# Cross-attention and routed FFN on one core: fixed regions per expert in the sorted copy, each batch scattered as it is routed

## The chip, the cores and the metric

One core of one Trainium2 chip. The metric is device time in microseconds (us) of one execution; the kernel before has a median of 1286.39 us over 3 runs (1283.93 to 1286.96).

## The reference, cut to what matters

```python
x = x + xattn(layernorm(x), W_qkv, W_o, ..., ctx, ctx, 54)   # 8 x 256 x 512, keep 54 of 256 scores
x = x + ffn(layernorm(x), gate_w, w13, w2, sw13, sw2)

# ffn, over 2048 tokens: 16 experts, 6 per token, and a shared one
scores = softmax(x @ gate_w.T)
topk_w, topk_ids = top_k(scores, 6);  topk_w /= topk_w.sum(-1) + 1e-20
for e in range(16):
    out += combine[:, e] * (silu(g_e) * u_e @ w2[e].T)    # g_e, u_e = split(x @ w13[e].T)
out += swiglu(x, sw13, sw2)                               # inner size 704, two sets of 352
```

## The kernel before, in words

**Attention stage.** A software pipeline over 8 batches of 256 tokens, iterations i = -2 to 9; each engine runs its own `iteration(i)` in an order written out by hand. TensorE (PE) does transposes, queries, scores, attention and projection. VectorE (DVE) finds the 54th largest score by rounds of max and match_replace, forms the low halves of split operands (line 954, `lo`) and the router's top 6. ScalarE (ACT) evicts the high halves and applies both layernorms (`norm_apply`, line 788). GpSimd (POOL) splits the context (lines 1422 to 1433) and takes the two roots of the layernorms (lines 1437 to 1439). SyncE (SP) loads the context, stores the normalized tokens (`store_xn2`, line 405) and fills the whole sorted copy with zeros, two DMAs of 2 MB an iteration (line 434). `xn2`, the normalized tokens of one batch, is one buffer: `ln2_apply` (line 799) waits until the batch before has been transposed and stored.

**Routing, after the last batch.** `ranks` (line 651) counts with matmuls over all 16 tiles how many earlier tokens chose each expert. DVE (lines 1282 to 1321) makes from it `idx`, six rows of the sorted copy for each token: the experts' blocks of 128 rows lie one behind the other, so no row is known before all counts are. POOL then scatters (line 1527): for each of 16 tiles of tokens it issues 6 indirect DMAs (line 1538) from a tile buffer `xb` that SP has loaded back from `xn2_dram`. SP loads the next tile into that buffer only when its scatter has landed (line 482).

**FFN stage.** `group` (line 674) goes over blocks of 128 tokens: first 16 tiles of tokens against the first half of the shared expert, then the sorted blocks (96 to 112) expert by expert, then 16 tiles against the second half. A block n does: transpose block n+1 (line 615), transpose the hidden values of n-1 (line 635), gate and up (line 625), down of n-1 (line 646). PE reads each block's weight slot from a table that DVE writes (lines 1330 to 1355). The first sorted block is loaded by SP (line 492) after all scatters have landed (line 489). The weights of expert 1 (line 486) are loaded before that wait. At the end POOL gathers each token's six rows (line 1583) by `idx`, and DVE adds them (line 1208). The buffers of the FFN stage lie in the same arena as those of attention: `hid` and `silu` are its last part.

```python
# POOL, lines 1537 to 1539: six scatters of one tile
for k in range(TOPK):
    pool.indirect_dma_start(sorted_dram[:, :], bass.IndirectOffsetOnAxis(idx_now[j // 2][:, j % 2, k:k + 1], 0),
                            xb[j], None).then_inc(scattered[j], 16)
```

## Time and profile before

| what | value |
|---|---|
| median of 3 runs | 1286.39 us (1283.93 to 1286.96) |
| span of the profiled execution (the page gives no other time of it) | 1288.6 us |
| PE busy | 1149.3 us, 89% |
| DVE / ACT / POOL busy | 610.8 / 301.8 / 524.5 us |
| HBM read / written | 115.51 / 95.42 MB |
| attention, up to the SiLU of shared tile 0 | 0 to 247.7 us |
| shared tiles 0 to 15 and the scatter | 247.7 to about 411 us |
| sorted blocks, then the second shared half with the gather | to about 1141 us, to 1288.6 us |

A timeline row has start, duration, engine, line and operation, and in brackets how long the engine stood idle before it and what ended that. A row of a line's own view has durations in ns (least, median, most) and the first and last start. "Landing" is the time from issue of a DMA until its data are there. Names of queues: SPq and POOLq are the sequencers of SP and POOL.

### The profile page before, as it was taken

What the parts mean: (1) busy time and instruction counts of PE and PEld (TensorE: products, weight loads), DVE (VectorE), ACT (ScalarE), POOL (GpSimd) and SP (SyncE); (2) the same over time, 40 slices, a digit from 0 to 9 for tenths busy, and PEclk for the clock granted to TensorE, in tenths of its full rate; (3) what the DMA queues carried; (4) which work ended last, traced back from release to release, by engine and by line L of the source; (5) the groups of instructions that cost most, each with busy time, mean ns of one, the idle gap of its engine ahead of it and who ended that gap; (6) DMA issues with size and microseconds to landing.
All of it is one profiled execution on the core that took longest, in us unless ns stands there. A gap on an engine that the chain in (4) does not pass through costs nothing.

```text
span 1288.6 us, 23745 instructions
## 1 busy us (share of the span) xinstructions
PE 1149.3 (89%) x6881; PEld 1064.6 (83%) x6882; DVE 610.8 (47%) x1372; ACT 301.8 (23%) x562; POOL 524.5 (41%) x379
## 2 busy tenths in 40 slices
PE   4799886878974999999999999999999999997882
PEld 4788785767864999999999999999999999996772
DVE  4789977474221333333333333333333333357775
ACT  3334522321110222221222222222222222221110
POOL 3442321057777444044304404414434040047775
PEclk9889988789996999999999999999999999999997
DMA  6877746236675442334244234424442422247776
GB/s 246 289 252 259 262 165 219 111 115 226 232 288 188 140 149 80 142 140 149 81 149 149 76 138 149 149 81 149 142 142 79 149 82 83 76 147 231 244 238 182
DMA packets 86420, 211.41 MB, mean 164 GB/s; under 512 B 10368, under 2 KB 10368, under 8 KB 83824
## 3 DMA queue, kind: packets, MB, share of 16 engines
q1 hardware_dynamic: 65504, 128.18, 28.7%
q0 software_dynamic: 20880, 82.79, 18.7%
q8 instruction: 18, 0.29, 0.1%
q14 instruction: 18, 0.15, 0.0%
HBM read 115.51 MB, written 95.42 MB: 164 GB/s over the span
## 4 chain that ended last, share of the span: by engine, by line
PE 57%; POOL 11%; issue 6%; DMA 3%; DVE 1%; POOLq 0%; DVEq 0%; SPq 0%
PE ps L625 33%; PE ps L646 18%; POOL sorted_dram L1538 7%; PE ps L615 4%; PE ps L635 3%; POOL raw L1583 2%; POOL x L1583 1%; DMA tab<-y_dram,idx_now 1%; POOL tab L1583 1%; DMA x<-y_dram,idx_now 1%; DVE acc L1208 1%; DMA raw<-y_dram,idx_now 1%; DMA sorted_dram<-arena,idx_now 0%; DMA arena<-sorted_dram 0%; POOL idx_now L1525 0%
## 5 line engine op out<-in xcount | busy, mean ns | idle before, releaser
L625 PE MATMUL ps<-slots,tail 128*128 (+1 forms) x3360 | 580.6, 328 | 0.0
L625 PEld LDWEIGHTS ps<-slots,tail 128*128 128x128 f32 x3360 | 544.1, 191 | 0.1
L646 PE MATMUL ps<-slots,tail 128*128 (+1 forms) x1260 | 312.6, 393 | 10.6 <-DVE tail L954 10.6
L646 PEld LDWEIGHTS ps<-slots,tail 128*128 128x128 f32 x1260 | 233.0, 189 | 53.0 <-issue 8.1
L1185 DVE TENSOR_TENSOR arena<-arena,ps 128x352 f32<-128x352 f32 x140 | 72.9, 520 | 359.8 <-ACT arena L834 359.7
L772 ACT ACTIVATE tail<-ps 128x512 fp32r<-128x512 f32 (+2 forms) x296 | 151.3, 557 | 372.5 <-PE ps L615 339.3
L954 DVE TENSOR_TENSOR tail<-ps,tail 128x512 fp32r<-128x512 f32 (+2 forms) x296 | 178.1, 637 | 85.9 <-ACT tail L772 85.6
L1504 POOL CAST slots<-raw 128x4352 fp32r<-128x4352 f32 x16 | 61.2, 3822 | 385.5 <-PE ps L646 379.1
L834 ACT ACTIVATE arena<-ps 128x352 f32<-128x352 f32 x140 | 65.2, 466 | 456.4 <-PE ps L625 456.4
L1506 POOL TENSOR_TENSOR slots<-raw,slots 128x4352 fp32r<-128x4352 f32 x16 | 153.3, 9583 | 1.4
L615 PE MATMUL ps<-ident,arena 128*128 128x128 f32 x560 | 86.5, 277 | 50.8 <-DMA arena<-xn_dram 25.9
L1196 DVE COPY arena<-ps 128x512 f32<-128x512 f32 x108 | 74.7, 691 | 120.2 <-PE ps L646 120.2
L615 PEld LDWEIGHTS ps<-ident,arena 128*128 128x128 f32 x560 | 68.7, 141 | 74.5 <-DMA arena<-xn_dram 33.6
L1538 POOL DMA_INDIRECT sorted_dram<-arena,idx_now x96 | 97.3, 1014 | 33.2 <-issue 27.6
L1583 POOL DMA_INDIRECT raw<-y_dram,idx_now x64 | 67.2, 1051 | 24.4 <-issue 15.8
L635 PE MATMUL ps<-ident,arena 128*128 128x128 f32 x420 | 70.2, 277 | 5.4 <-DVE arena L1185 5.4
L588 PE MATMUL ps<-slots,tail 128*128 128x512 f32 x192 | 53.2, 440 | 8.7 <-DVE tail L954 8.6
L1208 DVE SCALAR_TENSOR_TENSOR acc<-raw,wgt,acc 128x512 f32<-128x512 f32 (+1 forms) x64 | 47.8, 750 | 27.2 <-DMA raw<-y_dram,idx_now 26.2
L635 PEld LDWEIGHTS ps<-ident,arena 128*128 128x128 f32 x420 | 50.7, 142 | 7.4 <-DVE arena L1185 6.0
L588 PEld LDWEIGHTS ps<-slots,tail 128*128 128x128 f32 x192 | 40.8, 216 | 18.7 <-DVE tail L954 7.0
L558 PE MATMUL ps<-slots 128*128 128x256 f32 x384 | 49.2, 289 | 6.1 <-DVE slots L954 6.1
L558 PEld LDWEIGHTS ps<-slots 128*128 128x128 f32 x384 | 48.6, 198 | 7.1 <-issue 5.4
(141 smaller groups left out, 705.4 us busy)
## 6 DMA issues: line engine op xcount, KB each, us to landing
sorted_dram<-tab SPq DMA_DIRECT2D x14, 2048.0 KB, 11.8
arena<-sorted_dram SPq DMA_DIRECT2D x108, 256.0 KB, 2.7
y_dram<-arena SPq DMA_DIRECT2D x108, 256.0 KB, 2.0
raw<-w POOLq DMA_DIRECT2D x14, 1408.0 KB, 7.3
arena<-xn_dram SPq DMA_DIRECT2D x32, 256.0 KB, 3.1
raw<-w POOLq DMA_DIRECT2D x28, 256.0 KB, 7.6
acc<-x SPq DMA_DIRECT2D x8, 512.0 KB, 9.1
raw<-ctx_t SPq DMA_DIRECT2D x8, 512.0 KB, 4.9
```

Of the source, the lines that this page charges most:

```text
L558: mm = pe.matmul(ps_qo[:, j, :], w, a, start=n == 0, stop=n == len(prods) - 1)
L588: mm = pe.matmul(ps_y[t], o, w, start=n == 0, stop=n == len(prods) - 1)
L615: mm = pe.transpose(ps_bx[:, c, :], xb[j][:, c * P:(c + 1) * P], ident[:, :])
L625: mm = pe.matmul(bank, a[:, c, :], slots[:, bass.ds(off + at, INNER)], start=c == 0 and part == 0 and w == 0, stop=c == KC - 1 and part == 1)
L635: mm = pe.transpose(ps_ht[:, c, :], hid[:, c * P:(c + 1) * P], ident[:, :])
L646: mm = pe.matmul(ps_y[j % 2], a[:, c, :], slots[:, bass.ds(off + at, D)], start=c == 0 and part == 0 and w == 0, stop=c == HC - 1 and part ...
L772: act.activation(dst, src, ACT.Copy).then_inc(done, 1)
L954: dve.tensor_tensor(dst, src, f32(high), ALU.subtract).then_inc(done, 1)
L1196: dve.tensor_copy(ys[j % 2], ps_y[j % 2]).then_inc(y_taken, 1)
L1506: pool.tensor_tensor(slots[:, at + WSET:at + SLOT], raw[:, :], f32(slots[:, at:at + WSET]), ALU.subtract)\
L1538: pool.indirect_dma_start(sorted_dram[:, :], bass.IndirectOffsetOnAxis(idx_now[j // 2][:, j % 2, k:k + 1], 0), xb[j], None).then_inc(scatt ...
L1583: pool.indirect_dma_start(ring[i % RING], None, y_dram[:, :], bass.IndirectOffsetOnAxis(idx_now[j // 2][:, j % 2, k:k + 1], 0))\
```

## The change

In the sorted copy every expert gets a fixed region of 17 tiles (16 for all tokens and one for the pad), so a token's row is (expert's region + number of earlier tokens of that expert), known as soon as its own batch is routed. The counts are kept in `posbase` from batch to batch. After its router, each batch gets its ranks (PE), positions (DVE, four parts in the next iteration) and 12 scatters (POOL, six after the context split and six at the end of the iteration), straight from `xn2`, which now has three buffers, the third (batches 2 and 5) at the end of the arena, where `hid` and `silu` lie. POOL's loop scatters batches 0 to 4; batches 5, 6 and 7 follow `root2` of the last batch. Zeros are written only behind each expert's last row: 16 DMAs of 256 KB at a row read from a table, 3 more behind the last expert, and two of 2 MB in `y_dram`, all by SP after its last load of a shared tile. Blocks stay numbered as before; each gets its row in the sorted copy from a new table. The loops of the attention stage are unrolled.

```diff
@@ SyncE @@
-                    for half in range(2):
-                        sp.dma_start(sorted_v[:, bass.ds(i * 16 + (half * 8 + 16), 8), :],
-                                     zeros.unsqueeze(1).broadcast_to([P, 8, D])).then_inc(zero_filled, 16)
...
             with sp.Fori(1, TILES // UNROLL) as g:
                 for j in range(UNROLL):
                     n = g * UNROLL + j
-                    sp.wait_ge(scattered[j], g * (16 * TOPK))
-                    sp.nop(nofuse=True)
                     load_block(n, xn2_v, n, j)
+            sp.wait_ge(zeros_made, 1)
+            sp.wait_ge(pads_ready, 1)
+            for e in range(EXPERTS):
+                row = sp.value_load(pad_tab[0:1, e:e + 1], min_val=e * REGION, max_val=e * REGION + TOKENS)
+                sp.dma_start(sorted_dram[bass.ds(row, P), :], zeros).then_inc(padded, 16)
+            for half in range(2):
+                sp.dma_start(y_v[:, ROUTED - EXPERTS + half * 8:ROUTED - EXPERTS + half * 8 + 8, :],
+                             zeros.unsqueeze(1).broadcast_to([P, 8, D])).then_inc(padded, 16)
+            for m in range(1, UNROLL):
+                sp.dma_start(sorted_dram[bass.ds(row + m * P, P), :], zeros).then_inc(padded, 16)
             sp.wait_ge(w_ready, 1 + READY)
             sp.dma_start(raw[:, 0:W13], w13_v[:, 1, :]).then_inc(set2_in, 16)
             load_down(raw[:, W13:WSET], w2_v, 1, set2_in)
-            for j in range(UNROLL):
-                sp.wait_ge(scattered[j], 16 * TOPK * TILES // UNROLL)
+            def row_of(n):
+                return sp.value_load(row_tab[0:1, bass.ds(n, 1)], min_val=0, max_val=EXPERTS * REGION_TILES + UNROLL - 1)
+
+            def load_sorted(n, j):
+                row = row_of(n)
+                sp.wait_ge(bx_mm, n - UNROLL + 1)
+                sp.dma_start(xb[j], sorted_v[:, bass.ds(row, 1), :].rearrange("p o n -> p (o n)")).then_inc(xb_in[j], 16)
...
+            sp.wait_ge(tables_ready, 1)
+            sp.wait_ge(padded, 16 * (EXPERTS + UNROLL - 1 + 2))
+            for s in range(XN2S):
+                sp.wait_ge(scattered[s], 16 * TPB * TOPK * len(range(s, BATCH, XN2S)))
@@ TensorE @@
+            def ranks(b):
+                pe.wait_ge(sel_ready, b + 1)
+                pe.wait_ge(sc_taken, min(b + 4, BATCH))
+                if within(b - 1):
+                    pe.wait_ge(rank_taken, b)
+                pe.matmul(ps_rank[:, 0, :], upper[:, :], sel[:, 0, :], start=True, stop=True)
...
+                    mm = pe.matmul(ps_tot, ones[:, :], sel[:, t, :], start=t == 0, stop=t == TPB - 1)
...
-            ranks()
             gate_up(1, 1, 0)
             down(0, 0, 0)
+            ranks(BATCH - 1)
+            table_rows()
             group(0, start=2, static=0)
@@ ScalarE @@
             def ln2_apply(b):
-                if within(b - 1):
-                    act.wait_ge(x2_mm, b)
-                    act.wait_ge(xn2_stored, b * 16)
-                norm_apply(b, xn2, rstd2, shift2, ln2_rstd, xn2_ready)
+                if within(b - XN2S):
+                    act.wait_ge(x2_mm, b - XN2S + 1)
+                    act.wait_ge(xn2_stored, (b - XN2S + 1) * 16)
+                    act.wait_ge(scattered[b % XN2S], b // XN2S * (16 * TPB * TOPK))
+                norm_apply(b, xn2[b % XN2S], rstd2, shift2, ln2_rstd, xn2_ready)
...
+            act.wait_ge(scattered[XN2S - 1], 16 * TPB * TOPK * LAST_USES)
+            act.wait_ge(xn2_stored, 16 * (XN2S * LAST_USES))
             gate_silu(0)
@@ VectorE @@
+            def positions(b, part):
+                if part == 0:
+                    dve.wait_ge(rank_mm, b + 1)
+                    kstep.order()
+                    kstep.did(dve.tensor_tensor(posn[:, :, :], ps_rank, posbase[:, :].unsqueeze(1).broadcast_to([P, TPB, EXPERTS]),
+                                                ALU.add))
+                    kstep.did(dve.tensor_tensor_scan(run[:, :, :].rearrange("p t e -> p (t e)"),
...
+                elif part == 1:
+                    kstep.order()
+                    dve.tensor_tensor(posbase[:, :], posbase[:, :], ps_tot, ALU.add).then_inc(rank_taken, 1)
+                    kstep.did(dve.tensor_tensor(posn[:, :, :], posn[:, :, :], sel[:, :, :], ALU.mult))
+                    kstep.did(dve.tensor_tensor(chosen[:, :, :, :], run[:, :, :].unsqueeze(2).broadcast_to([P, TPB, TOPK, EXPERTS]),
...
+                elif part == 2:
...
+                    kstep.did(dve.tensor_tensor(picked[:, :, :, :], chosen[:, :, :, :],
...
+                    kstep.did(dve.tensor_tensor(weighed[:, :, :, :], chosen[:, :, :, :],
...
+                else:
...
+                        dve.tensor_reduce(idx[:, b * 2:b * 2 + 2, :], picked[:, :, :, :], AX.X, ALU.add).then_inc(idx_ready, 1)
+                    kstep.did(dve.tensor_reduce(wgt[:, b * 2:b * 2 + 2, :], weighed[:, :, :, :], AX.X, ALU.add))
...
+                if within(i - 3):
+                    positions(i - 3, 0)
+                    positions(i - 3, 1)
                 if within(i):
                     dve.wait_ge(sc_taken, i + 1)
                     first_round(i)
+                if within(i - 3):
+                    positions(i - 3, 2)
                 if within(i - 1):
                     lo(pt[1], ps_pt, pt[0], pt_hi, i, pt_lo)
...
+                if within(i - 3):
+                    positions(i - 3, 3)
...
+            dve.wait_ge(scattered[XN2S - 1], 16 * TPB * TOPK * LAST_USES)
+            dve.wait_ge(xn2_stored, 16 * (XN2S * LAST_USES))
             step.did(dve.memset(hid[:, INNER:HPAD], 0.0))
...
-            for k in range(TOPK):
-                step.did(dve.scalar_tensor_tensor(out=pick[:, :, :], in0=run[:, :, :], scalar=float(k + 1), in1=comb[:, :, :],
-                                                  op0=ALU.is_equal, op1=ALU.mult))
...
+            for half in range(2):
...
+                step.did(dve.tensor_tensor(wide, part.unsqueeze(2).broadcast_to(shape),
+                                           blocks_m[:, 1:EXPERTS, 0].unsqueeze(1).broadcast_to(shape), ALU.is_ge))
...
+                dve.tensor_tensor(rows, part, shifts[:, half, :], ALU.add).then_inc(rows_y_ready, 1)
@@ GpSimd @@
+            def scatter(b, t):
+                if t == 0:
+                    pool.wait_ge(idx_ready, b + 1)
+                    if within(b - 1):
+                        pool.wait_ge(scattered[(b - 1) % XN2S], ((b - 1) // XN2S + 1) * (16 * TPB * TOPK))
+                    step.alone()
+                    step.did(pool.tensor_copy(idx_now[0][:, :, :], idx[:, 2 * b:2 * b + 2, :]))
...
+                for k in range(TOPK):
+                    pool.indirect_dma_start(sorted_dram[:, :], bass.IndirectOffsetOnAxis(idx_now[0][:, t, k:k + 1], 0),
+                                            xn2[b % XN2S][:, t, :], None).then_inc(scattered[b % XN2S], 16)
...
                 if within(i + 2):
                     split_ctx_t(i + 2)
+                if within(i - 3):
+                    scatter(i - 3, 0)
                 if within(i + 3) and not (isinstance(i, int) and i < 0):
                     root1(i + 3)
                 if within(i):
                     split_ctx_n(i)
                 if within(i - 1):
                     root2(i - 1)
+                if within(i - 3):
+                    scatter(i - 3, 1)
...
             root2(BATCH - 1)
...
-            pool.wait_ge(idx_ready, 1)
-            pool.wait_ge(zero_filled, 16 * (ROUTED + EXPERTS) // 8)
...
+            for b in range(BATCH - 3, BATCH):
+                for t in range(TPB):
+                    scatter(b, t)
             split_into(2, 2 * SLOT)
```

## Rows read from the trace of the kernel before

**Rows 1.** The chain that ended last, from the page: shares of the span by line.
```profile
PE ps L625 33%; PE ps L646 18%; POOL sorted_dram L1538 7%; PE ps L615 4%; PE ps L635 3%; POOL raw L1583 2%; POOL x L1583 1%; DMA tab<-y_dram,idx_now 1%; POOL tab L1583 1%; DMA x<-y_dram,idx_now 1%; DVE acc L1208 1%; DMA raw<-y_dram,idx_now 1%; DMA sorted_dram<-arena,idx_now 0%; DMA arena<-sorted_dram 0%; POOL idx_now L1525 0%
```

**Rows 2.** The scatter's line 1538: durations in ns min/median/max, then its time to landing.
```profile
L1538 POOL DMA_INDIRECT sorted_dram<-arena,idx_now x96: 956/960/2523, 267.5 to 397.5; - x96
...
DMA to landing us min/median/max: 2.7/2.8/8.0
```

**Rows 3.** Timeline of 290 to 345 us, POOL: start, us, engine, line, operation.
```profile
303.25 0.21 POOL L1525 COPY idx_now<-idx 128x12 int32 x1
304.24 0.98 POOL L1538 DMA_INDIRECT sorted_dram<-arena,idx_now  x1 [0.78 <-POOL idx_now L1525]
...
305.52 0.96 POOL L1538 DMA_INDIRECT sorted_dram<-arena,idx_now  x1 [0.30 <-issue]
...
319.12 0.21 POOL L1525 COPY idx_now<-idx 128x12 int32 x1
```

**Rows 4.** Timeline of 370 to 420 us, around the first sorted tile.
```profile
372.35 4.09 PE L625 MATMUL ps<-slots,tail 128*128 128x352 f32 x24
...
400.40 4.38 SPq L464 DMA_DIRECT2D arena<-sorted_dram  x5
...
403.14 1.11 PE L615 MATMUL ps<-ident,arena 128*128 128x128 f32 x4 [24.65 <-DMA arena<-sorted_dram]
...
404.55 5.15 PE L625 MATMUL ps<-slots,tail 128*128 128x352 f32 x24
```

**Rows 5.** The chain in order of time, steady routed blocks: start, us, what.
```profile
605.65 3.84 PE ps L625 x24
...
612.32 3.84 PE ps L625 x24
```

**Rows 6.** Timeline of POOL, 0 to 250 us: one attention iteration and the last.
```profile
108.54 1.04 POOL L1422 CAST slots<-raw 128x1024 fp32r<-128x1024 f32 x1 [7.52 <-PE ps L538]
...
117.86 2.40 POOL L1433 TENSOR_TENSOR slots<-raw,slots 128x1024 fp32r<-128x1024 f32 x1
124.28 0.69 POOL L1437 TENSOR_TENSOR rstd<-ve,neghalf 128x2 f32<-128x2 f32 x1 [4.03 <-DVE ve L967]
...
243.78 0.69 POOL L1437 TENSOR_TENSOR rstd<-ve,neghalf 128x2 f32<-128x2 f32 x1 [13.51 <-DVE ve L967]
```

**Rows 7.** Windows: PE, weight load, DVE, ACT, POOL busy, clock, DMA share, GB/s.
```profile
129.30:153.50 24.20, 21.85 (x158) 20.36 (x159) 22.50 (x81) 10.83 (x16) 8.61 (x8) 1.00 0.67 241
```

**Rows 8.** Timeline of VectorE, 100 to 153 us.
```profile
118.43 1.88 DVE L1050 TENSOR_TENSOR rp<-rexp,rrec 128x32 f32<-128x32 f32 x1
...
127.90 1.23 DVE L954 TENSOR_TENSOR slots<-ps,slots 128x1024 fp32r<-128x1024 f32 x1 [1.16 <-ACT slots L772]
```

**Rows 9.** Timeline of 254 to 290 us: VectorE, gate_up of tile 2, POOL.
```profile
261.95 0.43 DVE L1311 SCALAR_TENSOR_TENSOR pick<-run,posn 128x256 f32<-128x256 f32 x1
262.29 0.42 DVE L1311 SCALAR_TENSOR_TENSOR arena<-run,posn 128x256 f32<-128x256 f32 x1
...
267.06 4.08 PE L625 MATMUL ps<-slots,tail 128*128 128x352 f32 x24
...
280.77 2.01 DVE L1343 TENSOR_TENSOR tab<-tab,delta 1x1792 f32<-1x1792 f32 x1
...
281.09 2.52 POOL L1538 DMA_INDIRECT sorted_dram<-arena,idx_now  x1 [0.30 <-issue]
```

**Rows 10.** Timeline of 196 to 290 us: the SiLU of tile 0.
```profile
247.69 0.46 ACT L834 ACTIVATE arena<-ps 128x352 f32<-128x352 f32 x1
```

**Rows 11.** Line 376 on SyncE: the load of a register from a table.
```profile
L376 SPq TENSOR_LOAD <-used_end x1: 747/747/747, 1032.7 to 1032.7; - x1
L376 SPq FUSED_REGOPS  x1: 178/178/178, 1033.5 to 1033.5; - x1
```

**Rows 12.** Line 440, issues of DMAs by SyncE.
```profile
L440 SPq DMA_DIRECT2D raw<-w x6: 331/432/476, 230.7 to 370.6; - x6
```

**Rows 13.** A window of 4 us in which the DMA engines are full, same columns.
```profile
206.00:210.00 4.00, 3.90 (x23) 3.85 (x23) 2.98 (x13) 2.65 (x5) 0.00 (x0) 0.64 1.05 408
```

More of the change, by code:

```diff
@@ L189, in xattn_moe @@
         ring += [tab[:, r * D:(r + 1) * D] for r in range(RING - len(ring))]
+        xn2_all = sb("xn2_all", [P, XN2S - 1, TPB, D])
+        xn2 = [xn2_all[:, s, :, :] for s in range(XN2S - 1)] + [xn2_last]
+        zeros = tab[:, 0:D]
+        pad_tab = sb("pad_tab", [1, EXPERTS], I32)
         ident = sb("ident", [P, P])
@@ L334, in xattn_moe @@
         xb_in = [sem(f"xb_in{j}") for j in range(UNROLL)]
-        scattered = [sem(f"scattered{j}") for j in range(UNROLL)]
+        scattered = [sem(f"scattered{j}") for j in range(XN2S)]
         bx_mm = sem("bx_mm")
@@ L446, in _ @@
             sp.dma_start(stage[:, 0:HALF_A], sw13_v[:, 0, 0:HALF_A]).then_inc(set0_in[0], 16)
-            with sp.Fori(STEADY, BATCH - 3) as i:
+            for i in range(STEADY, BATCH - 3):
                 iteration(i)
@@ L454, in _ @@
             load_down(stage[:, W13 - HALF_A:WSET - HALF_A], sw2_v, 0, set0_in[1])
-            for half in range(2):
-                sp.dma_start(y_v[:, ROUTED - EXPERTS + half * 8:ROUTED - EXPERTS + half * 8 + 8, :],
-                             zeros.unsqueeze(1).broadcast_to([P, 8, D])).then_inc(zero_filled, 16)
             iteration(BATCH - 1)
@@ L713, in iteration @@
                     queries(i + 2)
+                if within(i - 2):
+                    ranks(i - 2)
             pe.wait_ge(consts_made, 4)
@@ L717, in _ @@
                 iteration(i)
-            with pe.Fori(STEADY, BATCH - 3) as i:
-                iteration(i)
-            for i in range(BATCH - 3, BATCH + 1):
+            for i in range(STEADY, BATCH + 1):
                 iteration(i)
@@ L896, in _ @@
                 iteration(i)
-            with act.Fori(STEADY, BATCH - 3) as i:
-                step.enter(i, STEADY, TPB)
+            for i in range(STEADY, BATCH - 3):
                 iteration(i)
-                step.leave(BATCH - 3 - STEADY)
             def first_hi_half(half):
@@ L1259, in _ @@
                 iteration(i)
-            with dve.Fori(STEADY, BATCH - 3) as i:
-                step.enter(i, STEADY, DVE_STEPS)
-                rstep.enter(i, STEADY, ROUTER_STEPS)
+            dve.wait_ge(consts_made, 4)
+            for i in range(STEADY, BATCH - 3):
                 iteration(i)
-                step.leave(BATCH - 3 - STEADY)
-                rstep.leave(BATCH - 3 - STEADY)
             first_lo_half(0)
@@ L1478, in _ @@
                 iteration(i)
-            with pool.Fori(STEADY, BATCH - 3) as i:
-                step.enter(i, STEADY, TPB)
-                iteration(i)
-                step.leave(BATCH - 3 - STEADY)
-            for i in range(BATCH - 3, BATCH):
+            for i in range(STEADY, BATCH):
                 iteration(i)
@@ L1516, in _ @@
             root2(BATCH - 1)
-            pool.wait_ge(idx_ready, 1)
-            pool.wait_ge(zero_filled, 16 * (ROUTED + EXPERTS) // 8)
             def rows_of_two(g, j):
                 step.alone()
-                step.did(pool.tensor_copy(idx_now[j // 2][:, :, :], idx[:, bass.ds(g * UNROLL + j, 2), :]))
-            def scatter(g, first=False):
-                for j in range(UNROLL):
-                    if j % 2 == 0:
-                        if not first:
-                            for last in (j, j + 1):
-                                pool.wait_ge(scattered[last], g * (16 * TOPK))
-                        rows_of_two(g, j)
-                    pool.wait_ge(xb_in[j], g * 16 + 16)
-                    step.order()
-                    step.alone()
-                    for k in range(TOPK):
-                        pool.indirect_dma_start(sorted_dram[:, :], bass.IndirectOffsetOnAxis(idx_now[j // 2][:, j % 2, k:k + 1], 0),
-                                                xb[j], None).then_inc(scattered[j], 16)
-            scatter(0, first=True)
-            with pool.Fori(1, TILES // UNROLL) as g:
-                step.enter(g, 1, UNROLL // 2)
-                scatter(g)
-                step.leave(TILES // UNROLL - 1)
+                step.did(pool.tensor_copy(idx_now[j // 2][:, :, :], rows_y[:, bass.ds(g * UNROLL + j, 2), :]))
+            for b in range(BATCH - 3, BATCH):
+                for t in range(TPB):
+                    scatter(b, t)
             split_into(2, 2 * SLOT)
```

231 lines of the change are left out of this document (125 added, 106 removed).

## Prediction

> **What bounds the kernel now.** I read the chain of work first, then the stretch in which something other than TensorE (PE) stands in it. Well over half of the span in that chain is matmuls; the scatter's line 1538 alone holds 7% [rows 1]. That is the scatter after routing: 96 indirect DMAs between 267.5 and 398.5 us, each landing in about 2.8 us [rows 2]. One tile pair costs POOL 15.9 us: a copy of row numbers, about 1.0 us until the first DMA, and 12 DMAs 1.27 us apart [rows 3]. As a tile buffer is refilled only when its scatter has landed, PE's shared tiles are paced by POOL, at 7.9 us a tile. Then PE stands 24.65 us for the first sorted tile, whose load is issued at 400.40 when the last scatter is in; gate and up of tile 14 begin at 372.35, of tile 15 at 404.55 [rows 4]. Left alone, a block takes PE 6.66 us [rows 5]. The sorted blocks and the last 16 tiles keep their work and their order, so the time is decided before tile 15.
>
> **The change part by part.** Durations come from one execution of 1288.6 us span, 2.2 us above the median of the runs (1286.39); I take differences from its rows and set them against the median. A measurement of this kernel can tell about 0.3%, 3.9 us, from no change.
>
> *Attention, iterations 3 to 7: +11 us.* POOL now does in an iteration two splits and two roots, of which the rows show a cast of 1.04, a subtraction of 2.40 and a root of 0.69 [rows 6]; in all 8.6 us in an iteration of 24.2 us, in which VectorE (DVE) is busy for 22.5 [rows 7]. The scatter of a batch adds 16: 24.6 us, and the wait for the landing of the batch before adds up to 2.8. So POOL, idle until now for two thirds, is as full as DVE. DVE's nine new instructions a batch: five over 192 elements a partition, four small, and four waits among them. DVE's longest idle time, 1.16 us before the low half of the queries, cannot hide them: there it waits for ScalarE (ACT), and ACT for the second root [rows 8]. Two instructions of 256 elements start 0.34 us apart [rows 9], so 192 cost 0.26: 5 x 0.26 + 4 x 0.1 + waits of 0.1 = 1.8 us a batch, 9 us for five. Against that, a small tensor_tensor of the router starts at 118.43 and takes 1.88 us [rows 8], until POOL's subtraction from 117.86 on is over [rows 6]; its like in other places takes under 0.2. With POOL's second split later by six scatters this stretch goes in iterations 3 and 4, 3.4 us. Lower bound of the stage: 9 - 3.4 = 5.6 us. Upper bound with everything of POOL in series: 8.6 + 16 + 2.8 - 24.2 = 3.2 an iteration, 16 us. Laying POOL's order out (context split, six scatters, root, context split, root, six scatters) against DVE's shifted times I get 1.3, 1.6, 1.7, 1.7 and, in iteration 7, where the second root stands behind six scatters and a split, 3.8: 10.1 us, with a little stretching 11. The zero fill that leaves (14 DMAs of 2 MB by the code) bounds nothing here; its place is taken by the 96 scatters of 256 KB.
>
> *Batch 5 before the first SiLU: +15 us.* Its third buffer lies where `hid` and `silu` lie, so ACT and DVE wait for its scatter. POOL issues this only after the last root, which starts at 243.78 [rows 6] and is over, with its product, at 244.8. Copy to last issue 1.0 + 11 x 1.27, landing 2.8: 262.6, where the SiLU of tile 0 ran at 247.69 [rows 10]. Queued behind the waiting SiLU on ACT are the high halves of tile 1 and of the last `x2`, and so the last logits; behind the wait on DVE the last router. All of it moves by the 15 us. Lower bound 12 (DMAs back to back at 0.96), upper 20 (each stretched as below).
>
> *Ranks and tables: +1 us.* The ranks leave the place before gate and up of tile 1, which starts 4.8 us sooner after the logits; but the tables (28 small instructions for 28 before, narrower ones) now stand before the hidden product of tile 1, with PE in the wait of `table_rows`. I take gate and up of tile 2 at 267.06 [rows 9] plus 11 + 15 + 1. The cover is DVE's own idle time at this point; without it, 3 us more.
>
> *Tile 2 to tile 15: from 137.5 us (404.55 - 267.06) to 103.5.* Free running, 13 tiles take 13 x 6.66 = 86.6, and 5.5 more because next_lo pieces and the new row shifts on DVE (six passes over 720 elements, 0.95 each by [rows 9], for 12 passes of 256 before) keep tile 3's and tile 4's low halves waiting, which the loads' waits hid before: 92.1. The scatters of batches 6 and 7 end near 315 and are out of the way. But now the pads are on the path. SP issues them after its last tile load, which needs the transpose of tile 11: 8 x 6.66 + 5.5 - 1.2 = 57.6 us after tile 2. Each of the 16 first reads a row from a table: on SP such a read is 0.75 + 0.18 [rows 11] and an issue 0.43 [rows 12], 1.5 us with what lies between, 24 us. Behind them stand 5.0 MB (two of 2 MB, three of 256 KB); full DMA engines move 408 GB/s [rows 13]: 12.2 us, and 2 until it is seen: 95.8. Then SP reads the row of the first block and issues its load (1.5), behind the 2.1 MB of expert 1's weights in the same queue (5.3 us from 93.8), lands about 102, and PE needs 1.4 from there to gate and up of tile 15: 103.5. Lower bound 92.1, the free run; upper bound 119.5, with a pad at 2.5 us. Expert 1's weights come before the first sorted tile and POOL is free for their split, as now; of the blocks of expert 0, which cover the split, the change takes none away.
>
> The Trainium skill (DMA: Bandwidth & Descriptors, Latency and other measured facts) puts a floor of about 600 ns under such a read; this trace has 747 on SP, so I keep the trace's. By the page the pads would be issued 2.4 us sooner and the sum would be that much better.
>
> Later per-block reads of a row on SP (1 us in 6.66, loads two blocks ahead) are at no cost; without those two blocks of lead each would cost its 1 us. Unrolled loops: between -3 and +3 us, taken as 0, since in a looped iteration DVE has 1.7 us without work [rows 7], of which 1.16 is the wait above. Sum: 11 + 15 + 1 - 34 = -7, so 1286.4 - 7 = 1279 us.
>
> **The rivals.**
> (a) *Cheap pads.* If a pad is issued about as fast as its data move (256 KB at 408 GB/s, 0.64 us), they are done by 57.6 + 10 + 12 + 2 = 82 and tile 15 runs free: 92.1 against 137.5, sum -18.4, 1268 us. For it: the read was seen on SP once only. Against: 0.75 + 0.18 + 0.43 is what that one shows.
> (b) *Late pads, no change.* A pad at 2 us: +8, sum +1, 1287 us. Everything that the scatter gave back is then given to the queue of SP.
> (c) *POOL paces attention: slower.* The scatters stand before both roots, and behind the second root stand the layernorm, the eviction of the queries and DVE's next scores. A subtraction of DVE over two SBUF operands from 280.77 to 282.78 holds a scatter DMA that starts at 281.09 for 2.52 us instead of 0.96 [rows 9]: it begins when DVE is done. DVE has about 2.2 us of such instructions an iteration, half of it beside a scatter: +1.1. Then POOL's 8.6 + 16 + 2.8 + 1.1 = 28.5 us is the iteration: 4.3 x 5 = 21.5, and batch 5 costs 16: 21.5 + 16 + 1 - 34 = +4.5, 1291 us. It decides from an attention cost of about 18 us on, an iteration of 27.8. For it: POOL has hardly a microsecond left. Against: most scatter DMAs kept their 0.96 beside a busy DVE [rows 2]. The Trainium skill (SBUF — State Buffer, SBUF: two separate sides) says that a VectorE instruction with two SBUF inputs and a GpSimd one that reads SBUF exclude each other for the whole instruction; by that rule, the trace agrees.
> (d) *The change does only part of what it says.* Batches 5 to 7, 48 us of POOL, are scattered behind the stage. This is in the sum.
>
> **How the numbers follow.** Forecast case 0.45 (its own range 1272 to 1287, a quarter of it within 3.9 us or above), (a) 0.18, (b) 0.12, (c) 0.25. Faster: three quarters of the first and all of (a), 0.52. Same: a fifth of the first, most of (b), a little of (c), 0.20. Slower: 0.28. The range reaches from (a) with 6 us of a cheaper stage to (c) with 6 of a dearer one: 1262 to 1297.
>
> **What would show it.** Right: the span from one context split to the next 25 to 27 us in iterations 3 to 7; the SiLU of tile 0 near 273; no scatter after 320; PE waiting for one sorted load around 380 to 396, 5 to 15 us long, with SP issuing 16 pads 1.5 us apart before it; gate and up of tile 15 near 397. Wrong: an iteration above 27.8 us; a SiLU that does not wait for batch 5; no wait at tile 15; PE waits on weights or on sorted loads in the expert blocks.

## The result, and the profile after

The changed kernel takes 1284.8 us (median of 20 runs, 1281.41 to 1288.08), the kernel before 1286.6 in its 20 runs: ratio 0.9977, 95% interval 0.9969 to 0.9986, so about 3 us less (the two medians alone lie 1.8 apart), inside what the prediction took for no difference (0.3%). The forecast was 7 us less. The profiled executions span 1283.1 and 1288.6 us, 5.5 apart. HBM writes fell from 95.42 to 71.04 MB. Below, a run's distance from the changed kernel is its ratio less 0.9977, times 1287 us, good to about 2 us; row times come from one execution each.

First POOL, in the timeline of iteration 4 and at the end of the attention stage.

```profile
122.85 2.40 POOL L1494 TENSOR_TENSOR slots<-raw,slots 128x1024 fp32r<-128x1024 f32 x1
125.69 0.69 POOL L1498 TENSOR_TENSOR rstd<-ve,neghalf 128x2 f32<-128x2 f32 x1 [0.44 <-DVE ve L1004]
...
128.18 0.96 POOL L1520 DMA_INDIRECT sorted_dram<-xn_all,idx_now  x1 [0.30 <-issue]
...
159.07 2.76 POOL L1520 DMA_INDIRECT sorted_dram<-xn_all,idx_now  x1 [0.30 <-issue]
...
252.98 0.72 POOL L1498 TENSOR_TENSOR rstd<-ve,neghalf 128x2 f32<-128x2 f32 x1 [9.55 <-DVE ve L1004]
```

The second root, at 124.28 and, in the last batch, 243.78 before [rows 6], now starts at 125.69 and 252.98: the stage costs 9.2 us. Before it POOL still stands idle, 0.44 us here, 1.82, 0.17, 1.56, 0.18 and 9.55 in the batches after, and what ends this is DVE. But the two shortest of these waits, 0.17 (at 183.39) and 0.18 (at 232.58), hide the reverse: just ahead of them DVE is itself held, until POOL's split of the context is over. DVE's instruction takes 1.93 and 0.77 us there, 0.17 at the other roots:

```profile
180.82 2.39 POOL L1494 TENSOR_TENSOR slots<-raw,slots 128x1024 fp32r<-128x1024 f32 x1
181.31 1.93 DVE L1003 TENSOR_SCALAR negm<-mv 128x2 f32<-128x2 f32 x1
```

Most scatter DMAs take the 0.96 us of before [rows 2], a few up to 2.76.

The timeline from the last root to gate and up of tile 2:

```profile
255.25 0.19 PE L687 MATMUL ps<-sel,upper 128*128 128x16 bf16 x1 [5.18 <-DVE comb L1115]
...
255.40 6.08 PE L656 MATMUL ps<-slots,tail 128*128 128x352 f32 x24
...
272.70 0.46 ACT L870 ACTIVATE arena<-ps 128x352 f32<-128x352 f32 x1 [9.82 <-DMA sorted_dram<-arena,idx_now]
...
273.84 0.90 PE L666 MATMUL ps<-ident,arena 128*128 128x128 f32 x3 [11.04 <-DVE arena L1256]
...
278.80 6.31 PE L656 MATMUL ps<-slots,tail 128*128 128x352 f32 x24
...
287.31 0.19 DVE L1123 TENSOR_TENSOR posn<-ps,posbase 128x32 f32<-128x32 f32 x1 [5.10 <-PE ps L691]
...
293.13 1.28 PE L698 MATMUL ps<-ident,cols 112*1 112x112 f32 x6 [5.86 <-DVE slot_tab L1387]
...
295.75 4.81 PE L656 MATMUL ps<-slots,tail 128*128 128x352 f32 x24
```

The SiLU of tile 0, at 247.69 before [rows 10], waits for the scatter of batch 5 and runs at 272.70: 25.0 us later, 9.2 of them from the stage. Gate and up of tile 2 starts at 295.75 against 267.06 [rows 9], another 3.7 us. PE waits 5.86 us for the tables there; DVE, which makes them, had stood idle for 5.10 us until PE did the rank products of batch 7 (line 691), which stand behind gate and up of tile 1. And these matmuls, the row at 278.80, run at the lower clock: granted were 0.50 in their first 4 us, 0.83 in the kernel before, where they took 4.71 us:

```profile
258.75 4.71 PE L625 MATMUL ps<-slots,tail 128*128 128x352 f32 x24
```

The first row of the timeline was in no forecast: ahead of gate and up of tile 0 PE now waits 5.18 us to rank batch 6.

PE around tile 3 and the first sorted tile, and SP's queue (issues grouped, with the time that a group took):

```profile
320.16 4.20 PE L677 MATMUL ps<-slots,tail 128*128 128x512 f32 x9 [5.48 <-DVE tail L991]
...
385.08 4.09 PE L656 MATMUL ps<-slots,tail 128*128 128x352 f32 x24
399.17 1.12 PE L646 MATMUL ps<-ident,arena 128*128 128x128 f32 x4 [7.95 <-DMA arena<-sorted_dram]
400.58 5.26 PE L656 MATMUL ps<-slots,tail 128*128 128x352 f32 x24
```

```profile
358.54 0.33 SPq L475 DMA_DIRECT2D arena<-xn_dram  x1
360.22 16.74 SPq L498 DMA_DIRECT2D sorted_dram<-tab  x16
377.00 1.19 SPq L500 DMA_DIRECT2D y_dram<-tab  x2
378.39 6.01 SPq L503 DMA_DIRECT2D sorted_dram<-tab  x3
384.45 1.25 SPq L505 DMA_DIRECT2D raw<-w  x1
385.74 3.80 SPq L456 DMA_DIRECT2D raw<-w  x3
393.70 4.06 SPq L513 DMA_DIRECT2D arena<-sorted_dram  x4
```

The 24.65 us of [rows 4] are down to 7.95, and a burst in SP's queue ends them: 16 pads in 16.7 us, five more fills, weights, 3.2 us of waiting for the fills to land, and only at 393.70 the sorted load. Tile 15 starts at 400.58 (404.55 before), 104.8 us after tile 2 (137.5 before). That is 18.2 us more than 13 tiles of 6.66 us: 9.3 by tile 5, most of it where the down product of tile 3 waits 5.48 for DVE, and 8.8 at the end.

### The profile page after: what moved, and what is told of

The parts are those of the page before. It is cut to its first block, busy times and chain, and to the rows that moved or that the text cites. A ratio compares the mean times of both kernels' runs of the same rounds, so it can differ in the third digit from the quotient of the medians.

```text
span 1283.1 us, 24043 instructions
## 1 busy us (share of the span) xinstructions
PE 1153.5 (90%) x6894; PEld 1069.5 (83%) x6895; DVE 615.2 (48%) x1430; ACT 302.4 (24%) x562; POOL 525.4 (41%) x381
## 3 DMA queue, kind: packets, MB, share of 16 engines
HBM read 115.51 MB, written 71.04 MB: 145 GB/s over the span
## 4 chain that ended last, share of the span: by engine, by line
PE 68%; issue 5%; POOL 5%; DVE 4%; DMA 4%; SPq 2%; ACT 1%; POOLq 0%; DVEq 0%; ACTq 0%
PE ps L656 36%; PE ps L677 19%; PE ps L646 4%; PE ps L666 3%; PE ps L619 3%; POOL raw L1642 2%; PE ps L608 1%; DMA tab<-y_dram,idx_now 1%; POOL x L1642 1%; DMA x<-y_dram,idx_now 1%; POOL sorted_dram L1520 1%; DMA sorted_dram<-tab 1%; DVE tail L991 1%; DVE acc L1279 1%; PE ps L569 1%
## 5 line engine op out<-in xcount | busy, mean ns | idle before, releaser
L677 PE MATMUL ps<-slots,tail 128*128 (+1 forms) x1260 | 314.4, 394 | 10.5 <-DVE tail L991 10.2
L1520 POOL DMA_INDIRECT sorted_dram<-xn_all,idx_now x72 | 76.5, 1062 | 24.4 <-issue 18.9
L1642 POOL DMA_INDIRECT raw<-y_dram,idx_now x64 | 65.6, 1026 | 23.9 <-issue 13.7
L619 PE MATMUL ps<-slots,tail 128*128 128x512 f32 x192 | 56.2, 458 | 10.3 <-DVE tail L991 10.3
```

The lines of the kernel that those rows point to most:

```text
L619: mm = pe.matmul(ps_y[t], o, w, start=n == 0, stop=n == len(prods) - 1)
L677: mm = pe.matmul(ps_y[j % 2], a[:, c, :], slots[:, bass.ds(off + at, D)], start=c == 0 and part == 0 and w == 0, stop=c == HC - 1 and part ...
L1642: pool.indirect_dma_start(ring[i % RING], None, y_dram[:, :], bass.IndirectOffsetOnAxis(idx_now[j // 2][:, j % 2, k:k + 1], 0))\
```

## The experiments

Line numbers in rows are those of the kernel run.

**The wait for batch 5** (`e1_own_place`).

```diff
+        xn2_last, at = carve(arena, at, TPB, D)
         shifted, at = carve(arena, at, TPB, SEQ)
         probs, at = carve(arena, at, TPB, SEQ)
-        xn2_last, at = carve(arena, at, TPB, D)
@@ ACT and DVE, before the first SiLU @@
-            act.wait_ge(scattered[XN2S - 1], 16 * TPB * TOPK * LAST_USES)
-            act.wait_ge(xn2_stored, 16 * (XN2S * LAST_USES))
-            dve.wait_ge(scattered[XN2S - 1], 16 * TPB * TOPK * LAST_USES)
-            dve.wait_ge(xn2_stored, 16 * (XN2S * LAST_USES))
```

> The third buffer of the scattered batches gets a place of its own (the probabilities and the shifted scores, dead by then, lie over the hidden buffers instead), and the four waits of ScalarE and VectorE for batch 5 ahead of the first SiLU are gone. Theory (the wait for batch 5 lies on the path, 15.8 us of it, and nothing late stands behind it): SiLU of tile 0 near 257 us instead of 272.7, everything to tile 15 about 15 us sooner, since the pads follow the load of tile 11 and move along; about 13 to 15 us below the changed kernel, near 1270. Rival A (something else is due at about the same time, for instance the scatters of batches 6 and 7, which end at 313, or the transfers of tiles): less than 8 us come through. Rival B (nothing comes through, the wait is given back at the pads): within 2 us of the changed kernel.

Measured: 1270.9 us, ratio 0.9868 [0.9854, 0.9883], 14 us below the changed kernel. The wait was on the path, and gate and up of tile 2 starts at 282.22, 13.5 us sooner. But the SiLU moved to 261.1 only, 11.6 us, since PE's new wait now shows. Timeline of this run:

```profile
254.71 0.20 PE L687 MATMUL ps<-sel,upper 128*128 128x16 bf16 x1 [5.18 <-DVE comb L1113]
...
254.87 6.23 PE L656 MATMUL ps<-slots,tail 128*128 128x352 f32 x24
...
261.13 0.46 ACT L870 ACTIVATE arena<-ps 128x352 f32<-128x352 f32 x1 [4.76 <-PE ps L656]
```

**The ranks of batch 6** (`e12_ranks_behind`), on top of that run.

```diff
-                if within(i - 2):
+                if within(i - 2) and i != BATCH:
                     ranks(i - 2)
...
             gate_up(0, 0, 0)
+            ranks(BATCH - 2)
```

> As the run with a place of its own for the third buffer, and the rank products of batch 6 on TensorE stand behind gate and up of tile 0 instead of before it. Theory (in the changed kernel TensorE waits 5.18 us for the router's choice of batch 6 in front of gate and up of tile 0, in a place where it did not stand before, and then starts at the lower clock, 6.2 us for what takes 4.0; the wait for batch 5 hid this): gate and up of tile 0 near 250 instead of 254.9, SiLU of tile 0 near 256 instead of 261.1, and 5 to 7 us below that run, 1264 to 1266. Rival (the last layernorm and its two transposes hold the first SiLU and what follows it in any case): SiLU is sooner, the logits of the last batch are not, and the time is within 2 us of that run.

Measured: 1267.7 us, ratio 0.9849 [0.9833, 0.9864]; 2.4 us below the run before, where 5 to 7 were expected. The two intervals overlap, so the times alone don't exclude the rival.

```profile
249.81 4.00 PE L656 MATMUL ps<-slots,tail 128*128 128x352 f32 x24
...
255.15 0.18 PE L687 MATMUL ps<-sel,upper 128*128 128x16 bf16 x1 [1.34 <-DVE comb L1114]
...
256.83 0.46 ACT L871 ACTIVATE arena<-ps 128x352 f32<-128x352 f32 x1
...
262.31 1.11 PE L646 MATMUL ps<-ident,arena 128*128 128x128 f32 x4 [0.95 <-DMA arena<-xn_dram]
263.08 5.73 PE L656 MATMUL ps<-slots,tail 128*128 128x352 f32 x24
```

Gate and up came 5.1 us sooner and at the full clock (4.00 us for what took 6.23), the SiLU 4.3; gate and up of tile 1 only 3.0 (263.08 against 266.08): on the way PE waits 1.34 us for the router's choice, and 0.95 for the load of a tile. By the rows the truth lies between the two theories.

**Who paces attention** (`e6_dve_more`, `e7_pool_more`). One adds DVE work to each batch, the other about as much POOL work to five.

```diff
@@ e6_dve_more, DVE: three times @@
+                    kstep.order()
+                    kstep.did(dve.tensor_tensor(chosen[:, :, :, :], run[...], nth[...], ALU.is_equal))
@@ e7_pool_more, POOL, before the scatters of a batch @@
+                    if b < BATCH - 3:
+                        for _ in range(5):
+                            step.did(pool.memset(idle[:, :], 0.0))
+                            step.order()
```

> VectorE's comparison over 192 elements a partition is issued four times instead of once for every batch, each behind the end of the one before: 3 x 0.39 = 1.2 us of VectorE more a batch, and nothing for GpSimd. Theory (the attention stage grew by VectorE's new work, and GpSimd is not what it waits for): the last root comes 5 x 1.2 = 6 us later, and with the tables' batch the kernel is 6 to 8 us above the changed one. Rival (GpSimd's row of scatters paces the stage): VectorE's additions lie in its waits, the last root moves by under 2 us, the time by under 3.

> Five small fills on GpSimd (128 x 128, each behind the end of the one before, an estimate of 0.25 us each, 1.2 us in all, from the 0.20 us that such a fill takes at the start of the kernel) ahead of the scatters of batches 0 to 4, and nothing for VectorE. Theory (GpSimd had idled for 0.2 to 1.8 us before each second root): what the idle time does not cover comes out, 1.2 less 0.44, 1.82, 0.17, 1.56 and 0.18, 2 to 3 us at the last root, and 2 to 3 in the time. Rival (GpSimd paces the stage): 5 x 1.2 = 6 us at the last root and in the time.

Measured: 1.0022 [1.0011, 1.0033] with DVE's additions, 5.8 us above the changed kernel; 0.9992 [0.9981, 1.0003] with POOL's (1.25 us a batch), 1.9 above. The last root, the first row from the run with DVE's and the second from the one with POOL's:

```profile
258.24 0.72 POOL L1507 TENSOR_TENSOR rstd<-ve,neghalf 128x2 f32<-128x2 f32 x1 [10.83 <-DVE ve L1004]
```

```profile
256.54 0.72 POOL L1499 TENSOR_TENSOR rstd<-ve,neghalf 128x2 f32<-128x2 f32 x1 [9.87 <-DVE ve L1005]
```

Against 252.98, DVE's work comes out almost whole (5.3 of 6 us), POOL's in part (3.6 of 6.3), and of the latter 2.0 us fall in one batch, in which POOL itself stands idle for 3.71 us and the granted clock from 183 to 207 us is 0.79 (0.93 in the changed kernel). So DVE's chain is on the path of the stage, with hardly any slack, and POOL has under a microsecond a batch in reserve. How the 9.2 us divide is not shown by this, as no run takes DVE's new instructions out. The rows show more than one part. The stretch from the second root at 207.53 to the one at 232.58 is 4.8 us longer than before (25.05 against 20.21): PE's two long products take 12.5 us there instead of 10.1, at a clock of 0.73 from 207 to 232 us, DVE's held instruction costs 0.6, and the first of the two products starts 1.8 us later behind the root, with DVE's new instructions and the rank products ahead of it.

**The pads** (`e2_pads_first`, `e5_y_zeros_early`). The first issues all fills after the loads of tiles 4 to 7; the second only takes the two 2 MB fills out of the burst.

```diff
@@ e2_pads_first, SP @@
-            with sp.Fori(1, TILES // UNROLL) as g:
+            with sp.Fori(1, 2) as g:
...
                 sp.dma_start(sorted_dram[bass.ds(row + m * P, P), :], zeros).then_inc(padded, 16)
+            with sp.Fori(2, TILES // UNROLL) as g:
...
@@ e5_y_zeros_early, SP: the same two lines, moved @@
+            for half in range(2):
+                sp.dma_start(y_v[:, ...], zeros...).then_inc(padded, 16)
             iteration(BATCH - 1)
```

> SyncE issues the sixteen pads, the two 2 MB fills of y and the three last pads after the loads of tiles 4 to 7 instead of after those of tiles 12 to 15; nothing else is changed. Theory (the wait of 7.95 us before the block transpose of tile 15 is the pads' queue on SyncE): that wait is gone, tile 2 to tile 15 falls from 104.8 to about 96 us, and the kernel is 7 to 9 us below the changed one, unless the loads of tiles 8 and 9, which now stand behind 29 us of pads, come late: they have about 4 x 6.66 = 27 us of lead, so up to 3 us may come back. Rival (the bound at tile 15 is something else, such as the split of the weights of expert 1 or the last scatter): tile 15 starts as late as before and the time is unchanged within 2 us.

> The two fills of y with zeros (2 MB each) go back into the attention stage, ahead of the last batch's loads in SyncE's queue, and stand no longer between the sixteen pads and the weights of expert 1; the sixteen reads of a row stay where they are. Theory (what holds the first sorted load is the queue's whole burst, its bytes as well as its reads: sixteen issues of 1.1 us, then 5.0 MB and 3.3 MB of weights): the 4.2 MB take 10 us at 408 GB/s, and the wait of 7.95 us at tile 15 goes to under 1; 7 to 9 us below the changed kernel, and 1 us more for the lower clock behind such a wait. Rival A (the reads of the rows are what is late, and the bytes move beside them): the wait at tile 15 stays over 6 us. Rival B (the fills now hold the last loads of the attention stage): the last root comes over 2 us later and takes part of it back.

Measured: 0.9891 [0.9877, 0.9905], 11 us below the changed kernel, and 0.9906 [0.989, 0.9922], 9 us below it. In both the wait at tile 15 is gone. Two rows of the run without the 2 MB fills, against those of SP's queue above:

```profile
364.69 16.75 SPq L502 DMA_DIRECT2D sorted_dram<-tab  x16
381.64 1.38 SPq L504 DMA_DIRECT2D sorted_dram<-tab  x3
```

The sixteen pads take as long as before; the three behind them are issued in 1.38 us instead of 6.01. Behind 4.2 MB in its queue SP is thus held in the issue itself, and its rows' reads alone do not reach PE. Rival B holds too in this run's profile: its last root is at 258.46, 5.5 us late, and its tile 15 at 396.24. But that was the slowest of its four executions (1279.9 us against a median of 1275.8), and in the last run of this document, which has the two fills in the same place, the last root is at 253.85, 0.9 us late. So most of the 5.5 us need not be the usual price.

With all fills early the gain is above the 7.95 us of the wait: tile 15 then runs at the full clock. A window of 4 us from the start of its gate and up, first in the changed kernel, then in the run with the pads first (busy times, then granted clock, DMA share and GB/s):

```profile
400.58:404.58 4.00, 4.00 (x20) 4.00 (x19) 1.15 (x2) 0.83 (x2) 3.91 (x2) 0.68 0.23 68
```

```profile
390.18:394.18 4.00, 4.00 (x28) 4.00 (x26) 1.47 (x3) 0.93 (x2) 0.00 (x0) 1.00 0.23 66
```

The 24 matmuls take 5.26 and 4.08 us. The rest, some 2 us, isn't accounted for; in this run's profile already tile 2 starts 2.9 us sooner, before anything was changed.

**The tables** (`e4_tables_later`).

```diff
@@ PE @@
             ranks(BATCH - 1)
+            block_transpose(3, 3)
+            hidden_transpose(1)
+            gate_up(2, 2, 0)
+            down(1, 1, 0)
             table_rows()
-            group(0, start=2, static=0)
+            group(0, start=3, static=0)
@@ DVE @@
+            hidden(1)
             for part in range(4):
                 positions(BATCH - 1, part)
+            tokens_lo(3, 3)
+            hidden_lo(1)
+            add_tile(0, 0, 0)
...
```

> VectorE makes the product of tile 1's halves, the low halves of tile 3 and the first added tile before it makes the tables of the regions, and TensorE does gate and up of tile 2 before the table rows. Theory (the chain of small table instructions stands alone on the path and costs 5.9 us of TensorE's waiting at the table rows): gate and up of tile 2 starts 5 to 7 us sooner, some of which comes back as a wait at tile 3, since the row shifts and the low halves queue up behind the tables; 2 to 6 us below the changed kernel. Rival (VectorE is the bound of the whole stretch from the last router to tile 4, by its sum of work and not by its order): tile 2 is sooner but tile 4 begins where it did, and the time is the same within 1.5 us.

Measured: 1276.7 us, 0.9915 [0.9902, 0.9928], 8 us below the changed kernel, more than expected. Gate and up of tile 2 starts at 287.73 instead of 295.75, tile 15's at 394.31 instead of 400.58, and PE's wait for the tables falls from 5.86 to 0.59 us. The order of DVE's and PE's work was the bound, not its sum.

**The row shifts** (`e3_late_shift`, `e10_shift_tiles`). Six passes over 720 elements stand in one piece before tile 4. The first run puts half a shift into each of the first four sorted blocks, the second behind each of tiles 4 to 7.

```diff
-            for half in range(2):
-                ...
+            def shift_part(half, p):
+                if p == 0:
+                    step.did(dve.tensor_tensor(wide, part..., blocks_m..., ALU.is_ge))
+                    step.order()
+                    step.did(dve.tensor_tensor(wide, wide, skipped..., ALU.mult))
+                else:
+                    step.did(dve.tensor_reduce(shifts[:, half, :], wide, AX.X, ALU.add))
+                    step.order()
+                    dve.tensor_tensor(rows, part, shifts[:, half, :], ALU.add).then_inc(rows_y_ready, 1)
@@ in the loop over j of the four blocks @@
+                shift_part(j // 2, j % 2)
```

> The two row shifts of VectorE (a comparison, a product, a sum over 720 elements and an addition for each half) move from before tile 4 into the first four sorted blocks, a half shift for each. Theory (the 5.48 us wait of the down product of tile 3 is these passes): that wait falls to under 1 us, all loads and with them the pads follow sooner, and the kernel is 4 to 5 us below the changed one. Rival (the pads swallow it: they start by SyncE's own clock and not by tile 11's): the wait at tile 3 goes, the one at tile 15 grows by as much, and the time is the same within 1.5 us.

> The row shifts of VectorE, which stand in one piece before tile 4 in the changed kernel and stood in the first sorted blocks in the run that gained nothing, are spread over tiles 4 to 7, one half pass (1.1 to 2.4 us) behind each. Theory (the loss in the sorted blocks was a comparison of two operands in SBUF, 5.75 us long beside GpSimd's split of expert 1's weights, where it takes 1.4 alone; beside the tiles GpSimd has no such work): the wait at tile 3 goes, no new one comes at tiles 4 to 7 or in the sorted blocks, tile 15 starts 5 to 7 us sooner than in the changed kernel and the kernel is 5 to 7 us below it. Rival (VectorE has no room in a block of 6.66 us for a half pass wherever it stands): waits of 1 to 2 us come up in tiles 4 to 7, and less than 2 us are left.

Measured: 0.9965 [0.9952, 0.9977], 1.5 us below the changed kernel and within the error of it, for the first; 0.9918 [0.9901, 0.9935], 7.6 us below, for the second. The pads did not swallow the first one's gain, as the rival had it: tile 15 started at 393.23, 7.3 us sooner. It went in the sorted blocks: at the end of these, SP's last read of a block's row starts 0.4 us sooner than in the changed kernel (1102.8 against 1103.2), in the second run 10.5 (1092.7). Timelines of DVE, POOL and PE there, in the first run:

```profile
408.71 1.44 DVE L1426 TENSOR_TENSOR x<-idx,blocks_m 128x720 f32<-128x720 int32 x1
...
422.28 5.75 DVE L1426 TENSOR_TENSOR x<-idx,blocks_m 128x720 f32<-128x720 int32 x1
```

```profile
417.23 9.58 POOL L1585 TENSOR_TENSOR slots<-raw,slots 128x4352 fp32r<-128x4352 f32 x1
```

```profile
430.17 4.20 PE L677 MATMUL ps<-slots,tail 128*128 x9 [3.93 <-DVE tail L991]
```

The comparison takes 1.44 us alone and 5.75 beside POOL's split of weights. (These are expert 2's, not expert 1's as the expectation has it: expert 1's are split from 395.21 on.) It ends 1.2 us after that split's end (426.81), which is about its own time: both its operands lie in SBUF, as both of the split's do, and it begins when the other is over. The Trainium skill (SBUF — State Buffer, SBUF: two separate sides) has a VectorE instruction with two SBUF inputs and a GpSimd one that reads SBUF take a shared port pair for the whole instruction, one after the other; by that rule, this trace agrees. PE then waits 3.93 us for the low half behind it, and its next matmuls run at the lower clock (4.20 us for what takes 2.22). Beside tiles 4 to 7 POOL has no such work: both comparisons take 1.44 us there, and the same edit gains.

**Together** (`e13_five`, `e14_spread`): the own place, ranks behind, tables later and shifts in tiles 4 to 7; the first with all fills after the loads of tiles 4 to 7, the second with the pads in two lots and the two 2 MB fills in the attention stage.

```diff
@@ e14_spread, SP @@
+            for half in range(2):
+                sp.dma_start(y_v[:, ...], zeros...).then_inc(padded, 16)
             iteration(BATCH - 1)
...
+            with sp.Fori(1, 2) as g: ...
+            for e in range(EXPERTS // 2): ...
+            with sp.Fori(2, 3) as g: ...
+            for e in range(EXPERTS // 2, EXPERTS): ...
             for m in range(1, UNROLL): ...
+            with sp.Fori(3, TILES // UNROLL) as g: ...
```

> All that the runs before point to, together: a place of its own for the third buffer (measured 14 us), rank products of batch 6 behind gate and up of tile 0 (5 to 7), pads issued after the loads of tiles 4 to 7 (measured 12), tables behind tile 2's gate and up (measured 8, of which some belongs to VectorE's order around tile 3), and the row shifts of VectorE spread over tiles 4 to 7, one half pass behind each (5). Theory (these waits lie one behind the other on one path): the gains add to some 38 to 46 us less what overlaps, 1240 to 1250. Rival (the scatters of batches 6 and 7, which keep GpSimd until 300 to 313, become the bound of the first sorted load, or the pads then hold up the loads of tiles 8 and 9): one wait of 5 to 15 us comes up at tile 8 or 15, and the time is 1250 to 1262.

Measured: 1261.4 us, 0.9795 [0.9778, 0.9811]. The rival's wait came, 16.36 us at tile 8. SP's queue and PE in this run:

```profile
276.96 20.77 SPq L498 DMA_DIRECT2D sorted_dram<-tab  x16
297.77 1.21 SPq L500 DMA_DIRECT2D y_dram<-tab  x2
299.18 11.02 SPq L503 DMA_DIRECT2D sorted_dram<-tab  x3
310.55 37.16 SPq L475 DMA_DIRECT2D arena<-xn_dram  x8
```

```profile
324.31 1.11 PE L650 MATMUL ps<-ident,arena 128*128 128x128 f32 x4 [16.36 <-DMA arena<-xn_dram]
```

The burst of 33.6 us no longer fits into four tiles' lead (27 us), and the load of tile 8, behind the fills, is issued at 310.55 only and lands 13.7 us later. Alone, with the pads first, these had begun at 294.25 in a path that was itself late.

> As the run of five parts together, but the pads in two lots of eight, one behind the loads of tiles 4 to 7 and one behind those of tiles 8 to 11, and the two 2 MB fills of y back in the attention stage. Theory (the 16.4 us wait at tile 8 in that run is the burst of 33.6 us in SyncE's queue between the loads of tiles 7 and 8, longer than the 27 us by which loads run ahead): that wait goes, no wait over 1 us is left from tile 4 to the end of the shared tiles, tile 15 starts near 362 and the kernel runs in 1242 to 1247 us. Rival (a sorted load then waits for weights, for the split of expert 1 or for a scatter): a wait of 3 to 10 us at tile 15, 1248 to 1256.

Measured: 1246.0 us (1243.07 to 1248.06), 0.9676 [0.966, 0.9692]: 3.2% below the kernel before, 39 us below the changed one. SP's queue:

```profile
278.07 10.21 SPq L502 DMA_DIRECT2D sorted_dram<-tab  x8
288.38 14.68 SPq L479 DMA_DIRECT2D arena<-xn_dram  x4
304.06 11.56 SPq L509 DMA_DIRECT2D sorted_dram<-tab  x8
315.83 1.39 SPq L511 DMA_DIRECT2D sorted_dram<-tab  x3
317.31 12.38 SPq L479 DMA_DIRECT2D arena<-xn_dram  x4
```

From tile 4 on (289.46) each shared tile takes 6.66 us, tile 15's gate and up starts at 362.72, and no wait of PE over 1.7 us is left from tile 0 to the end of the sorted blocks. (In the second shared half, with the gather, some of 1.1 to 3.7 us remain, as in the changed kernel.) Two things changed against the run before, the lots and the place of the 2 MB fills; which of them ended the wait at tile 8 was not separated. The single gains (16.5, 11, 8 and 7.6) would add to 43.

## Why the prediction was right in its path and wrong in its size

The chain was right: tile 15 is where the scatter had ended, and what takes its place is the stage, batch 5 before the SiLU, the tables, and SP's pads. The term for the tables was not. In the two profiled executions its terms stand so:

| term | forecast | measured |
|---|---|---|
| attention | +11 | +9.2 |
| batch 5 before the first SiLU | +15 | +15.8 |
| ranks and tables | +1 | +3.7 |
| tile 2 to tile 15 | -34 | -32.7 |
| sum at tile 15 | -7 | -4.0 |

The other 1.5 us between the two spans lie behind tile 15 and have no named cause.

- *Attention.* Near in size (9.2 in bounds of 5.6 to 16), and in part in why. Work added to DVE comes out almost whole, so its new instructions are on the path. The working had them as the main cost, POOL's order as the rest, and no part for the clock; the rows show all three, and no run divides them.
- *Batch 5.* Right, and shown by its removal. The 14 us that came back are less than 15.8, because the step had overlooked PE's order: the ranks of batch 6 stand ahead of gate and up of tile 0 and wait for the router. The wait for batch 5 covered that.
- *Ranks and tables: the step that failed.* The prediction put this term at +1: 4.8 us gained by the place of the ranks, and the tables covered by "DVE's own idle time at this point", with 3 us more if they were not. The gain came: gate and up of tile 1 starts 6.1 us behind the first SiLU instead of 11.1. The cover did not. DVE has idle time, 5.10 us, but ahead of the rank products of batch 7, for which it waits; behind them it works without a pause, and PE waits 5.86 us for the tables. A second part was in no term: PE comes from an 11.04 us wait for the hidden values of tile 0, and gate and up of tile 1 takes 6.31 us at the lower clock instead of 4.71. The term measured 3.7, which is 2.7 of the 3 us between forecast and profile; that the errors of the other terms (-1.8, +0.8 and +1.3) nearly cancel is luck. The tables' part is shown: with them later 8 us come back, while gate and up of tile 1 still takes 6.42 us. The clock's part was not tested by itself.
- *Tile 2 to 15.* The sum held to 1.3 us, by luck, as two errors have opposite signs. The early stalls were 9.3 us, not 5.5: the shifts stand in one piece of 7 us before the low halves. The pads cost 8.8, not 11.4: a read of a row took 0.27 us, not 0.75 [rows 11], a pad 1.09 and not 1.5, but the first began 63.5 us after tile 2 and not 57.6. Rival (a), cheap pads, needed them still cheaper or, as it turned out, without 4.2 MB behind them.
- *Rival (c), POOL paces attention*, falls as a whole: it needed an attention cost of about 18 us, and added POOL work came out in part only. Its mechanism is there in small, as POOL's split holds DVE for 1.8 and 0.6 us in two batches.
- *Rival (d)*: as said, batches 5 to 7 are scattered behind the stage (the last DMA at 313.14), and it was in the sum.
- *The signs.* The SiLU at 272.70, the last scatter at 313.14 and a wait of 7.95 us for one sorted load came as named. The pads were 1.09 us apart, not 1.5. One stretch between second roots is 30.6 us long, above the 27.8 that were to speak against the forecast; but the same stretch had 28.7 in the kernel before.

In the two profiles, tiles 2 to 15 without a stall would have given back 50.9 us (137.5 less 13 x 6.66). The attention stage took 9.2 of them, batch 5 15.8, ranks and tables 3.7, the early stalls 9.3 and the pads 8.8: all but 4. With the waits behind the attention stage moved, 39 us are there.

## What to carry to other kernels

When a wait goes, list every queue into which its work and its consumers have moved, the order of PE and SP too, and price each as if the wait that now hides it were gone. Small table work on VectorE belongs behind what TensorE needs next, not ahead. A burst of fills in a load queue must be shorter than the lead of the loads, counted after all other gains.

## What the runs showed of the hardware

SP's register reads from a table, in the changed kernel (ns: least, median, most):

```profile
L497 SPq TENSOR_LOAD <-pad_tab x16: 264/268/474, 359.2 to 375.9; - x16
```

The same read was 747 ns in [rows 11], which the prediction took for all sixteen. The kernel before makes that read of line 376 on the other engines' queues as well, in 293 (POOL), 314 (PE), 483 (ACT) and 558 ns (DVE), so a single row was a weak ground for a term of 24 us. The Trainium skill (DMA: Bandwidth & Descriptors, Latency and other measured facts) puts a floor of about 600 ns under it; here the trace does not agree, and it decides.

- An issue of a 256 KB fill on SP took 0.46 us (three in 1.38), but 2.0 with 4.2 MB ahead of it in the queue (6.01) and 3.7 in the run of five parts with all fills early, where POOL's last scatters ran at the same time (11.02).
- After its 7.95 us of standing still TensorE had a granted clock of 0.50 from 399 to 403 us, the lower of its two levels (1.2 GHz), and 0.68 over the 4 us of the matmuls shown: 1.2 us more on top of the wait (5.26 us against 4.08).
- A VectorE instruction with two SBUF operands was stretched from 1.44 to 5.75 us by a split of weights on GpSimd, and one of two columns with one operand from 0.17 to 1.93 us by a split of the context.
